# A two-layer attention and expert kernel on eight cores: layer-1 scores for the maxima cut to 96 keys a tile, smaller first loads, and a new order of all engines

### Which function is being tuned?

```python
# x, ctx: (32, 128, 128); 16 heads of 8; every matmul in float32
x = x + attn0(layernorm(x), ctx)        # rope, softmax over all 128 keys, Wo
x = x + moe(layernorm(x))               # 8 experts 128->256->128, relu, the two best by gate
x = x + attn1(layernorm(x), ctx)        # biases, rope; a query sees keys q-64 .. q only
x = x + ternary_ffn(layernorm(x))       # 128->512->128, gelu, 8-bit activations, ternary weights

def attn1(query, key):                  # WINDOW = 64, d = 8
    q = rope(query @ q_w.T + q_b) * d ** -0.5
    k = rope(key @ k_w.T + k_b)
    scores = q . k_window               # keys q-64 .. q, others masked
    m = max(scores)
    e = exp(scores - m)
    return (e / sum(e)) @ v_window @ o_w.T + o_b
```

### What does the change do?

Four things change at once.

1. The layer-1 scores for the maxima are made tile by tile: for each 32 queries only 96 keys (`NEAR`), and in 16 products of 32 rows, 32 columns and 384 elements in place of four of 32 rows, 128 columns and 512. The masks under them go from 512 to 384 elements, and the maxima of layer 1 read 768 elements a partition in place of 1024.
2. The first packs are cut anew: the rope table is held once for a layer (the factor of the queries goes into the head mask), the first query weights are a pack of their own, and the layer-1 pack is split in two. The queues take other packs in another order.
3. `scores_turned` is split into `turned_products` and `turned_shift`, the part that needs the maxima.
4. All orders, and the table of banks, are new. Warm-up matmuls go from 28 to 16.

```diff
+NEAR = WINDOW + 32
 PACKS = {
     "a": (("x0", D), ("ident", 128)),
-    "b": (("ctx0", S), ("wk0", 2 * D), ("ropek0", 2 * 128)),
-    "c": (("wq0", 2 * D), ("ropeq0", 2 * 128), ("hmask", PER_ROW), ("pick", PER_ROW)),
+    "b": (("ctx0", S), ("wk0", 2 * D)),
+    "c": (("rope0", 2 * 128), ("hmask", PER_ROW), ("pick", PER_ROW)),
+    "q": (("wq0", 2 * D),),
     "d": (("x1", D), ("ctx1", S), ("identb", 64)),
     "e": (("x2", D), ("x3", D), ("ctx2", S), ("ctx3", S), ("wv0", D)),
...
-    "j": (("wk1", 2 * D), ("wq1", 2 * D), ("wv1", D), ("rope1", 4 * 128), ("mask", ROWS * 2 * 64), ("bq", 2), ("bk", 2),
-          ("bv", 1)),
+    "j": (("wk1", 2 * D), ("wv1", D), ("rope1", 2 * 128), ("bk", 2), ("bv", 1)),
+    "m": (("wq1", 2 * D), ("mask", ROWS * 2 * 64), ("bq", 2)),
 }
...
+        def near(c):
+
+            first = max(0, 32 * (c - 2))
+            return slice(first, first + NEAR)
...
-            for p in "abdfgi":
+            for p in "acdjfgi":
                 sp.dma_start(packs[p][:, :], t[f"pack_{p}"]).then_inc(loaded[p], 16)
...
-                for p in "cehj":
+                for p in those:          # "bqehm"
...
-                    for c in range(ROWS):
-                        for r in range(ROWS):
-                            at = row_group(r)
-                            pe.matmul(into[r][row_group(c), :], identb[at, at],
-                                      maskb[at, c, 0, :].unsqueeze(1).broadcast_to([32, 4, 128]), start=True,
-                                      stop=False, skip_group_check=True)
-                for r in range(ROWS):
-                    mm = pe.matmul(into[r], Q[u][row_group(r), :], K4[u][row_group(r), :, :], start=(L == 0), stop=True,
-                                   skip_group_check=True)
...
+                for c in range(ROWS):
+                    for r in range(ROWS):
+                        at = row_group(r)
+                        pe.matmul(into[r][row_group(c), 0:PER_ROW * NEAR], identb[at, at],
+                                  maskb[at, c, 0, near(c)].unsqueeze(1).broadcast_to([32, PER_ROW, NEAR]), start=True,
+                                  stop=False, skip_group_check=True)
+                for c in range(ROWS):
+                    for r in range(ROWS):
+                        mm = pe.matmul(into[r][row_group(c), 0:PER_ROW * NEAR], Q[u][row_group(r), row_group(c)],
+                                       K4[u][row_group(r), :, near(c)], start=False, stop=True, skip_group_check=True)
...
-            keep_warm(10, "xn", 0); turn_xn(0); keep_warm(8, "k", 0); project_k(0); project_q(0); keep_warm(6, "xn", 2); project_k(1)
-            scores(0); keep_warm(3, "xn", 2); turn_xn(1); project_k(2); keep_warm(1, "xn", 2); turn_xn(2)
-            project_q(1); project_v(0); project_q(2); turn_max(0); scores(1); scores_turned(0); scores(2)
+            keep_warm(9, "xn", 0); project_k(0); keep_warm(1, "xn", 0); turn_xn(0); keep_warm(2, "q", 0);
+            project_q(0); keep_warm(2, "xn", 2); project_k(1); keep_warm(2, "xn", 2); scores(0); project_v(0);
+            turn_xn(1); project_q(1); turn_xn(2); project_k(2); project_q(2); turn_max(0); scores(1);
+            turned_products(0); turned_shift(0); scores(2); turn_xn(3); turn_max(1); weighted(0, 0); weighted(0, 1);
...
-            moe_out(2, 7); scores(6); scores_turned(4); turn_max(5); turn_xn(7); project_q(7); scores_turned(5)
-            scores(7); turn_max(6); weighted(4, 0); weighted(4, 1); weighted(5, 0); weighted(5, 1)
+            moe_out(2, 7); turn_max(4); scores(6); turned_products(4); turn_max(5); turn_xn(7); turned_shift(4);
+            project_q(7); turned_products(5); turned_shift(5); scores(7); turn_max(6); weighted(4, 0);
+            weighted(4, 1); weighted(5, 0); weighted(5, 1); turned_products(6); turned_shift(6); turn_o(4);
...
             def maxima(u, p):
...
+                    seen = bank("max", u, p).rearrange("p (r x) -> p r x", r=2)[:, :, 0:PER_ROW * NEAR].rearrange(
+                        "p r (h k) -> p r h k", h=PER_ROW)
```

More of the change, by code:

```diff
@@ L271, in build @@
         k_turning = sem("k_turning")
+        k1_turning = sem("k1_turning")
+        k1_ready = sem("k1_ready")
         k_biased = sem("k_biased")
@@ L478, in mask_keys @@
                     pool.wait_ge(loaded["c"], 16)
-                if unseen(pool, k_ready, run_of(L, s) + 1):
+                if L == 0 and unseen(pool, k_ready, run_of(L, s) + 1):
                     pool.wait_ge(k_ready, run_of(L, s) + 1)
+                if L == 1 and unseen(pool, k1_ready, layer1_run(run_of(L, s)) + 1):
+                    pool.wait_ge(k1_ready, layer1_run(run_of(L, s)) + 1)
                 pool.tensor_tensor(K4[u][:, :, :], K[L][:, s, :].unsqueeze(1).broadcast_to([128, PER_ROW, 128]),
@@ L587, in _ @@
[L587 to L596, removed]
+            constants_small(); norm_eps(0, 0); inverse_std(0, 0); constants(0); constants(1); constants(2);
@@ new lines, in _ @@
+            spread_pick(); constants(3); norm_eps(0, 1); inverse_std(0, 1); mask_queries(0); norm_eps(0, 2);
+            inverse_std(0, 2); constants(4); mask_queries(1); mask_keys(2); mask_keys(3); norm_eps(0, 3);
+            inverse_std(0, 3); constants(5); mask_queries(2); mask_queries(3); rotate_k1(3); rotated_k1(3);
+            rotate_k1(4); norm_eps(1, 0); norm_eps(1, 1); inverse_std(1, 0); inverse_std(1, 1); gate_gap(0);
+            gate_weights(0); gate_picks(0); norm_eps(1, 2); norm_eps(1, 3); inverse_std(1, 2); inverse_std(1, 3);
@@ new lines, in _ @@
+            gate_gap(1); gate_weights(1); gate_picks(1); norm_eps(2, 0); gate_gap(2); inverse_std(2, 0);
+            norm_eps(2, 1); inverse_std(2, 1); mask_keys(4); mask_keys(5); gate_weights(2); gate_picks(2);
+            with_bo(0); rotated_k1(4); with_bo(1); with_bo(2); ternary_round(0); norm_eps(2, 2); mask_keys(6);
+            inverse_std(2, 2); ternary_round(1); mask_keys(7); ternary_low(0); mask_queries(4); mask_queries(5);
+            norm_eps(2, 3); inverse_std(2, 3); ternary_high(0); mask_queries(6); mask_queries(7); ternary_low(1);
@@ L598, in _ @@
+            ternary_high(1); with_bo(3); biased(0); norm_eps(3, 0); norm_eps(3, 1); inverse_std(3, 0);
+            inverse_std(3, 1); norm_eps(3, 2); inverse_std(3, 2); norm_eps(3, 3); inverse_std(3, 3); biased(1);
+            biased(2); biased(3)
         @block.tensor
@@ L660, in project_q @@
                 if u == 0:
[L661 to L664, removed]
+                    if unseen(pe, loaded["q"], 16):
+                        pe.wait_ge(loaded["q"], 16)
+                if L == 1 and unseen(pe, loaded["m"], 16):
+                    pe.wait_ge(loaded["m"], 16)
                 for used, times in held_before(("q", u)):
@@ L720, in scores @@
-                for r in range(ROWS):
-                    mm = pe.matmul(into[r], Q[u][row_group(r), :], K4[u][row_group(r), :, :], start=(L == 0), stop=True,
-                                   skip_group_check=True)
-                    if r % 2:
-                        mm.then_inc(s_ps, 1)
+                if L == 0:
+                    for r in range(ROWS):
+                        mm = pe.matmul(into[r], Q[u][row_group(r), :], K4[u][row_group(r), :, :], start=True, stop=True,
+                                       skip_group_check=True)
+                        if r % 2:
+                            mm.then_inc(s_ps, 1)
+                    return
@@ new lines, in scores @@
+                for p in "dm":
+                    if unseen(pe, loaded[p], 16):
+                        pe.wait_ge(loaded[p], 16)
+                for c in range(ROWS):
[4 more added lines that the diff above has]
+                                  stop=False, skip_group_check=True)
@@ L726, in turn_max @@
+                for c in range(ROWS):
+                    for r in range(ROWS):
+                        mm = pe.matmul(into[r][row_group(c), 0:PER_ROW * NEAR], Q[u][row_group(r), row_group(c)],
+                                       K4[u][row_group(r), :, near(c)], start=False, stop=True, skip_group_check=True)
+                        if r % 2 and c == ROWS - 1:
+                            mm.then_inc(s_ps, 1)
             def turn_max(u):
@@ L754, in scores_turned, with turned_shift @@
                               stop=False, skip_group_check=True)
+            def turned_shift(u):
+                into = [bank("turned", u, p)[:, i * 512:(i + 1) * 512] for p in range(PAIRS) for i in range(2)]
                 if unseen(pe, mT_sb, u + 1):
@@ L954, in _ @@
-            turn_xn(5); moe_out(1, 3); moe_bias(1); moe_logits(2); project_q(4); moe_hidden(2, 0); moe_out(1, 4)
-            project_q(5); moe_hidden(2, 1); moe_out(1, 5); moe_out(1, 6); moe_hidden(2, 2); moe_out(1, 7)
-            moe_out(2, 0); scores(4); moe_turn_comb(2); moe_out(2, 1); moe_hidden(2, 3); moe_bias(2)
-            moe_hidden(2, 4); moe_out(2, 2); moe_out(2, 3); scores(5); turn_xn(6); turn_max(4); moe_hidden(2, 5)
```

(89 more changed lines are left out.)

132 lines of the change are left out of this document (40 added, 92 removed), and 29 rows, old and new, of the table BANKS.

### Where does the old version spend its time?

One profiled execution on the slowest core, in us unless ns is written; L12 is line 12 of the kernel. 1 busy time (PEld: TensorE's weight loads), 2 busy tenths in 40 slices (PEclk: granted clock), 3 DMA queues, 4 the chain that ended last, 5 costly groups with the idle time before them and its releaser, 6 DMA issues.

```text
span 109.3 us, 2921 instructions; the slowest of 8 cores (108.3 to 109.3 us)
## 1 busy us (share of the span) xinstructions
PE 99.7 (91%) x1104; PEld 69.7 (64%) x1104; DVE 72.0 (66%) x245; ACT 59.8 (55%) x149; POOL 51.2 (47%) x101
## 2 busy tenths in 40 slices
PE   6998995898999999999999999999889989799771
PEld 2264582474786889979999986595446537433440
DVE  5415999765962425529573868998975427999871
ACT  5004354465579483364466563281287388598970
POOL 8600768104704262968941448930999004362000
PEclk9999999999999999999999999999999999999997
DMA  3999999700000000000000000000000000000012
GB/s 59 196 248 315 297 325 301 191 19 6 0 0 0 6 3 3 0 6 0 0 0 0 0 6 0 0 3 6 0 0 6 0 6 0 0 3 0 0 30 72
DMA packets 2462, 5.75 MB, mean 53 GB/s; under 512 B 272, under 2 KB 1424, under 8 KB 2192
## 3 DMA queue, kind: packets, MB, share of 16 engines
q1 hardware_dynamic: 1872, 3.07, 9.9%
q10 hardware_dynamic: 576, 2.50, 8.1%
HBM read 5.30 MB, written 0.26 MB: 51 GB/s over the span
## 4 chain that ended last, share of the span: by engine, by line
PE 47%; DVE 15%; issue 9%; ACT 9%; POOL 8%; DMA 8%; SPq 1%; DVEq 0%; ACTq 0%; POOLq 0%
PE PS L869 12%; PE PS L884 11%; DMA pack_d<-in_pack_d 8%; DVE nmax L1235 6%; PE PS L721 4%; PE PS L780 4%; PE PS L753 3%; POOL Qmasked L492 3%; ACT hact L1113 2%; ACT P L1044 2%; PE PS L654 2%; POOL fw1q L539 1%; PE PS L855 1%; POOL fw2q L539 1%; DVE pack_e L1342 1%
## 5 line engine op out<-in xcount | busy, mean ns | idle before, releaser
L1235 DVE TENSOR_REDUCE nmax<-PS 128x8 f32<-128x1024 f32 x16 | 19.1, 1219 | 3.9 <-PE PS L721 3.8
L1085 ACT ACTIVATE hid<-PS,pack_f 128x128 f32<-128x128 f32 (+1 forms) x48 | 16.4, 401 | 8.7 <-PE PS L869 8.4
L1044 ACT ACTIVATE P<-PS 128x1024 f32<-128x1024 f32 x16 | 15.9, 1027 | 5.4 <-PE PS L761 5.4
L462 POOL TENSOR_SCALAR var_eps<-moments 128x1 f32<-128x1 f32 x16 | 3.6, 227 | 28.5 <-DVE moments L1175 28.4
L869 PE MATMUL PS<-xgT,pack_g 128*128 128x128 f32 (+1 forms) x96 | 16.7, 312 | 0.0
L884 PE MATMUL PS<-pack_h,hid 128*128 128x128 f32 x128 | 16.7, 276 | 0.0
L884 PEld LDWEIGHTS PS<-pack_h,hid 128*128 128x128 f32 x128 | 15.6, 192 | 0.2
L869 PEld LDWEIGHTS PS<-xgT,pack_g 128*128 128x128 f32 x96 | 13.8, 191 | 0.8
L721 PE MATMUL PS<-Kmasked,Q 32*128 32x512 f32 x64 | 9.1, 639 | 1.9 <-DVE nmax L1235 1.5
L608 PE MATMUL PS<-warm 128*128 128x512 bf16 x28 | 9.0, 469 | 1.0 <-POOL warm L435 1.0
L471 POOL TENSOR_TENSOR rstd<-var_eps,minus_half 128x1 f32<-128x1 f32 x16 | 9.0, 568 | 0.6
(11 more groups left out here) (175 smaller groups left out, 192.3 us busy)
## 6 DMA issues: line engine op xcount, KB each, us to landing
pack_h<-in_pack_h ACTq DMA_DIRECT2D x1, 1024.0 KB, 12.0
pack_g<-in_pack_g SPq DMA_DIRECT2D x1, 1024.0 KB, 18.2
pack_j<-in_pack_j ACTq DMA_DIRECT2D x1, 834.5 KB, 18.1
pack_i<-in_pack_i SPq DMA_DIRECT2D x1, 512.0 KB, 18.4
pack_b<-in_pack_b SPq DMA_DIRECT2D x1, 320.0 KB, 6.0
pack_e<-in_pack_e ACTq DMA_DIRECT2D x1, 320.0 KB, 8.2
pack_c<-in_pack_c ACTq DMA_DIRECT2D x1, 260.0 KB, 4.9
fb<-in_fb SPq DMA_DIRECT2D x1, 256.0 KB, 16.7
```

Of the source, the lines that this page charges most:

```text
L1044: act.activation(P[u % 4][:, 8 * p:8 * p + 8, :], bank("turned", u, p).rearrange("p (h q) -> p h q", h=8), ACT.Exp).then_inc(exp_ready, 1)
L1085: act.activation(hid[expert(g, e) % HID_BUFFERS][:, c, 0:n, :], bank("hid", g, e)[:, c * n * 128:(c + 1) * n * 128].rearrange("p (b q) -> ...
L1235: dve.tensor_reduce(nmax[:, u, 8 * p:8 * p + 8], bank("max", u, p).rearrange("p (h k) -> p h k", h=8), AX.X, ALU.max, negate=True).then_in ...
```

### How long did it take before?

| what | value |
|---|---|
| time, median of 3 runs | 111.9 us |
| profiled execution: its time, its span on the slowest core | 111.53 us, 109.3 us |
| spans of the 8 cores | 108.3 to 109.3 us |
| TensorE matmuls busy | 99.7 us (91%) |
| VectorE, ScalarE, GpSimd busy | 72.0, 59.8, 51.2 us |
| maxima (L1235), 16 in all | 19.1 us, 1219 ns each |
| warm-up matmuls (L608), 28 | 9.0 us |
| HBM read | 5.30 MB |
| chain that ended last, by engine | PE 47%, DVE 15%, issue 9%, ACT 9%, POOL 8%, DMA 8% |

### Did it help?

The kernel now needs 2.8% more time.

The change made the kernel slower. It took 115.66 us (median of 4 runs, 114.72 to 122.58) against 111.92 us before; the ratio is 1.0285, with a 95% interval of 1.0225 to 1.0345. The run of 122.58 us is left out of the ratio, because one die ran disturbed in it; the other three took 114.72, 115.08 and 116.23 us.

A forecast was written before the change was run, and what follows sets the result against it. TensorE, busy 99.7 of 109.3 us, was taken to bound the kernel's middle. Start 0.5, layer-1 scores 0.8 and maxima 0.2 summed to 1.5 us saved, giving 110.4 us, range 109.0 to 112.0.

The forecast's parts named there:

- three savings: Start 0.5 us, layer-1 scores on TensorE 0.8 us, layer-1 maxima on VectorE 0.2 us; 1.5 us in sum.
- The new order should win about as much as it loses: All instruction orders of the kernel: gains and losses of the new order were to cancel, so no time was counted.
- the shorter maxima: Layer-1 maxima on VectorE: 1.18 to about 0.9 us each, 2.2 us in all, of which 0.2 us was counted.
- Fewer warm-up matmuls fill time in which TensorE waits anyway: TensorE's warm-up matmuls: fewer of them were to cost nothing, as they fill waiting time; no time counted.
- The start: Loads until 10.04 us: packs a, b, c ahead of pack d, 128 KB less at some 250 GB/s, 0.5 us.
- it should be kept: After the start, VectorE's maxima lead until 19.3 us, unchanged, so the 0.5 us gained should last.
- Layer-1 scores: Layer-1 masks and products on TensorE: 0.05 us from masks, products at best 0.8 us; 0.2 us a unit, 0.8 for four.
- The way to the other side that was named: Layer-1 products: 16 float32 tiles not side by side, 2.3 us more a unit, near 120 us; slower in all 0.17.
- a poor new order alone: Orders of the whole kernel: a poor new order by itself would give some 113 us; slower in all 0.17.

### Why was the prediction wrong?

The forecast was 110.4 us by three savings and a neutral order; the changed kernel took 115.66 us in the median, 2.85% more than before (2.25% to 3.45%).

**The main cause.** In the new orders small instructions of VectorE on TensorE's path (the last addition of Q, xn, and the split maxima, 0.17 to 0.35 us each) meet long ones of GpSimd (masks, rotations, ternary weights, 0.7 to 2 us each), and VectorE is then held up until GpSimd's instruction ends: an addition of 16 values a partition took 1.24 us in place of 0.17. TensorE stands still behind them, for 0.8 to 1.0 us at each of three transposes, and on three cores of eight its granted clock then fell to half for some microseconds. With GpSimd's order alone altered so that its long instructions wait for VectorE's small ones, the changed kernel took 109.2 us, 1.9% less than the kernel before; with just the four waits of that order taken away again it took 114.4 us, 2.4% more than the kernel before.

**Step by step.**

- "The new order should win about as much as it loses": this is the step that failed. It was put at zero with no look at what runs beside what. VectorE's groups that stretched add up to more than the 2.2 us that the shorter maxima saved: its busy time went from 71.8 to 75.1 us on the fastest cores whose clock held, and to 70.0 us with GpSimd's order altered. Without any fall of the clock the kernel lost 1.9 us from fastest core to fastest, and 1.6 us from slowest to slowest (109.3 to 110.9 us). With three places of TensorE's order put back, and the overlaps left, a core took 0.8 us less.
- "Fewer warm-up matmuls fill time in which TensorE waits anyway": as a statement on the number of them this stands, as the kernel with GpSimd's order altered has the same 16 and keeps a clock of 0.992 or more. But that idle time is free was wrong. Behind a stretch of 4 us in which TensorE was busy for 1.71 us, the clock fell to half on some cores at 20 to 27 us. Eight warm-up matmuls in that idle time gave back 1.4% of the time, 1.6 us; the kernel was then still 1.45% above the kernel before, the other 1.6 us of the 3.2 us measured.
- The start, 0.5 us from 128 KB less ahead of pack d: the direction was right and the size too small. The scores of unit 0 began 1.04 us earlier. The count went by the bytes of all packs, while pack d's own queue had 260 KB (packs a and c) ahead of it in place of 448 KB (a and b); on core 0 the work that waited for pack d began at 7.56 us in place of 9.85. The order of the start changed as well, and no run separates the two. That "it should be kept" failed: the lead was 0.65 us at 18 us and gone by 20 us, at the stretched Q addition, cast and transpose.
- Layer-1 scores, 0.2 us a unit off TensorE: right in size, 1.43 us before and 1.22 us after, and partly luck. The masks' own time fell by 0.05 us (0.43 to 0.38 us), as counted, but the products, from which 0.14 us was expected, hardly got shorter (1.14 to 1.13 us). What made up for it was not counted: the first product starts 0.17 us after the first mask in place of 0.36 us. In the kernel before, with nothing else changed, these tiles brought 0.3 us in all and not the 1.0 us counted for them: the 0.8 us on TensorE and the shorter maxima (1.22 to 0.95 us each) ran mostly into other waits.
- The way to the other side that was named, that 32x32 tiles of float32 might not run side by side, did not come: 32 instructions of 384 elements took 1.13 us. The other, a poor new order alone, at some 113 us, is what came, and it was named with no mechanism and held unlikely (0.17 for slower in all).

**What stays open.** The delay by the overlaps and the fall of the clock were separated only in part: GpSimd's altered order takes both away at once, as it removes the idle time that lowers the clock. VectorE's order was never put back, and in the kernel before some instructions were stretched as well (the casts took 0.28 us in the mean, and 0.18 with GpSimd's order altered), so how much of the meeting comes from VectorE's order, how much from GpSimd's and how much from the earlier start is not shown. Why one core's clock falls and another's with the same idle time does not, no run tells.

### What carries over to other kernels?

When an order changes, read VectorE and GpSimd together: list VectorE's short instructions that read SBUF twice, cast or scale, and look for a long GpSimd instruction that starts just ahead of each. If the mean of such a group goes up from one profile to the next with shapes unchanged, it is waiting and not working. Put GpSimd's long work under reductions out of PSUM, or let it wait for the short instruction: four such waits, in which GpSimd stood idle, were worth some 5 us of 114. Idle stretches of TensorE cost twice where its clock falls behind them: here some 1.6 us for the waits and 1.6 us for the clock.

### What did the runs show of the hardware that was not expected?

- A long instruction of GpSimd held up even an instruction of VectorE of 16 elements a partition for all that was left of it: 0.17 us became 1.24 us. In the profile the held-up instruction stands as busy, not as waiting. Memsets on GpSimd did so too: the first xn took 1.47 us in place of 0.35 us while GpSimd zeroed buffers, from 4.32 to 5.80 us.
- Sixteen bf16 matmuls of 32x32 tiles took 0.43 us at 512 elements and 0.38 us at 384. The float32 products, 32 instructions in place of 8 and three quarters as long, took 1.13 us in place of 1.14, and began 0.17 us after the first mask in place of 0.36. Whether the shorter masks or the narrower product tiles let them begin sooner, no run tells.
- In the profiled execution the clock fell to half on three cores of eight, behind 1.71 to 1.75 us of TensorE's work between 16 and 20 us, and held on core 7 behind the same 1.71 us.
